# Moving the strided order of two block turns from VectorE to the engines that write their inputs

## The edit

x1 and p1_n are now written in the order (q k i) in which the turns read them. ScalarE's x1 therefore reads y2 with a step of four elements (16 bytes) and writes contiguously. GpSimd's p1_n reads p1 contiguously and writes with a step of 128 elements (512 bytes) in its innermost loop of four. The two turns on VectorE read and write contiguous rows. GpSimd's y3, which needs x1 in the plain order, reads x1 contiguously, and reads lr3 and writes y3 with a step of four elements.

```diff
-        p1_n, p1_t = sb("p1_n", [P, H, N]), sb("p1_t", [P, 4, H, 32])
+        p1_n, p1_t = sb("p1_n", [P, 4, H, 32]), sb("p1_t", [P, 4, H, 32])
@@ normalise2 (ScalarE)
-                    act.activation(x1[:, r % 3, :], y2[:, :], ACT.Identity, bias=ln2[:, 14:15],
-                                   scale=ln2[:, 13:14]).then_inc(x1_s, 1)
+                    act.activation(x1[:, r % 3, :].rearrange("p (q k i) -> p q k i", q=4, k=KT3),
+                                   y2[:, :].rearrange("p (k i q) -> p q k i", k=KT3, q=4), ACT.Identity,
+                                   bias=ln2[:, 14:15], scale=ln2[:, 13:14]).then_inc(x1_s, 1)
@@ turn_p1 (VectorE)
-                    dve.transpose(z1[:, :, :].rearrange("p h n -> p (h n)").rearrange("p (q k i) -> p q k i", q=4, k=H),
-                                  p1_n[:, :, :].rearrange("p k (i q) -> p q k i", q=4)).then_inc(p1b_s, 1)
+                    dve.transpose(z1[:, :, :].rearrange("p h n -> p (h n)"),
+                                  p1_n[:, :, :, :].rearrange("p q k i -> p (q k i)")).then_inc(p1b_s, 1)
@@ turn_x1 (VectorE)
-                    dve.transpose(x1_blocks[:, :].rearrange("p (q k i) -> p q k i", q=4, k=KT3),
-                                  x1[:, r % 3, :].rearrange("p (k i q) -> p q k i", k=KT3, q=4)).then_inc(x1b_s, 1)
+                    dve.transpose(x1_blocks[:, :], x1[:, r % 3, :]).then_inc(x1b_s, 1)
@@ normalise_p1 (GpSimd)
-                    pool.tensor_tensor(p1_n[:, :, :], p1[:, :, :], rden1[:, :].unsqueeze(2).broadcast_to([P, H, N]),
+                    pool.tensor_tensor(p1_n[:, :, :, :].rearrange("p q k i -> p k i q"),
+                                       p1[:, :, :].rearrange("p k (i q) -> p k i q", q=4),
+                                       rden1[:, :].unsqueeze(2).unsqueeze(3).broadcast_to([P, H, 32, 4]),
                                        ALU.mult).then_inc(p1_n_s, 1)
@@ residual3 (GpSimd)
-                    pool.tensor_tensor(y3[:, :], lr3[:, :], x1[:, r % 3, :], ALU.add).then_inc(y3_s, 1)
+                    pool.tensor_tensor(y3[:, :].rearrange("p (k i q) -> p q k i", k=KT3, q=4),
+                                       lr3[:, :].rearrange("p (k i q) -> p q k i", k=KT3, q=4),
+                                       x1[:, r % 3, :].rearrange("p (q k i) -> p q k i", q=4, k=KT3), ALU.add).then_inc(y3_s, 1)
```

## What the kernel has to compute

```python
mask = (adj > 0) | eye                      # layer 0
xl = (x @ W1).reshape(B, N, H, F)           # B = 128, N = 128, H = 4, F = 256
e = leaky_relu(asrc + adst); e = where(mask, e, NEG_INF)
attn = softmax(e, axis=1)                   # this is p1 in the kernel
h = elu(einsum('bsdh,bshf->bdhf', attn, xl) + b1)
h = gat_layer(h, mask, W2, ...)             # one head: p2
x1 = layernorm(x + h)                       # y2 -> x1
Wh = x1 @ W3                                # layer 1
attention = softmax(where(adj > 0, leaky(s_i + s_j), -9e15), axis=1)   # p3
out = layernorm(x1 + leaky(einsum('bij,bjf->bif', attention, Wh)))     # y3 -> out
```

## Where the time went without the edit

| | before |
|---|---|
| time, median of three runs | 2490.14 us |
| the profiled execution: its own time, its span | 2496.99 us, 2495.2 us |
| TensorE matmul busy | 2384.6 us (96%) |
| VectorE busy | 1826.1 us (73%) |
| ScalarE busy | 1787.6 us (72%) |
| GpSimd busy | 1640.9 us (66%) |
| mean granted TensorE clock | 0.985 of full speed |

### Its profile

The page is one execution under the profiler, slowest core; times in us unless marked ns, Lnnn a source line. Parts: engine busy times, 40 slices in busy tenths (PEclk is TensorE's granted clock), DMA queues, the critical chain, the costliest instruction groups (busy, mean ns, idle before and its releaser), DMA issues.

```text
span 2495.2 us, 57734 instructions
## 1 busy us (share of the span) xinstructions
PE 2384.6 (96%) x17280; PEld 2306.3 (92%) x17280; DVE 1826.1 (73%) x4738; ACT 1787.6 (72%) x4750; POOL 1640.9 (66%) x1545
## 2 busy tenths in 40 slices
PE   4999999999999999999999999999999999999994
PEld 3999999999999999999999999999999999999983
DVE  7677777777777777777777777777777777777773
ACT  3577777777777777777777777777777777777773
POOL 2666666666666666666666666766666666666751
PEclk7999999999999999999999999999999999999997
DMA  5344334333343343333334333434334433334331
GB/s 173 103 126 130 119 125 130 121 123 121 126 126 124 123 126 126 121 126 125 123 125 128 119 126 124 126 123 130 124 124 126 125 122 126 121 123 127 123 102 48
DMA packets 310727, 305.92 MB, mean 123 GB/s; under 512 B 28945, under 2 KB 209169, under 8 KB 310417
## 3 DMA queue, kind: packets, MB, share of 16 engines
q1 hardware_dynamic: 310416, 302.22, 38.2%
HBM read 201.06 MB, written 101.06 MB: 121 GB/s over the span
## 4 chain that ended last, share of the span: by engine, by line
POOL 50%; issue 47%; DVE 1%; POOLq 1%; ACT 0%; DMA 0%; SPq 0%; ACTq 0%
POOL xl_lo L1063 12%; POOL xt_lo L1005 6%; POOL y L1030 6%; POOL x_lo L1047 6%; POOL p_n L984 5%; POOL x_b L997 4%; POOL mask L1018 3%; POOL z L1011 2%; POOL p_lo L1055 2%; POOL mask L1022 1%; POOLq L172 1%; POOL z L1038 1%; DVE y L765 1%; POOL z L991 1%; DVE lr L765 0%
## 5 line engine op out<-in xcount | busy, mean ns | idle before, releaser
L376 PE MATMUL pair<-w_hi,ht_hi 128*128 128x258 f32 x2048 | 423.4, 288 | 1.3 <-DVE ht_lo L822 1.3
L376 PE MATMUL pair<-w_hi,ht_lo 128*128 128x258 f32 x2048 | 414.2, 284 | 0.0
L376 PE MATMUL pair<-w_lo,ht_hi 128*128 128x258 f32 x2048 | 413.5, 284 | 0.0
L376 PE MATMUL wide<-w_hi,xt_hi 128*128 128x344 f32 x1536 | 340.6, 330 | 32.6 <-DVE w_lo L748 11.8
L1038 POOL TENSOR_TENSOR z<-rows,mask 128x512 f32<-128x512 f32 x128 | 149.4, 1168 | 304.6 <-DMA rows<-att_d 304.6
L376 PE MATMUL wide<-w_lo,xt_hi 128*128 128x344 f32 x1536 | 330.5, 323 | 0.0
L1063 POOL TENSOR_TENSOR xl_lo<-xl,xl_hi 128x1024 fp32r<-128x1024 f32 x128 | 308.0, 2406 | 34.2 <-ACT xl_hi L571 34.1
L376 PE MATMUL wide<-w_hi,xt_lo 128*128 128x344 f32 x1536 | 329.7, 322 | 0.0
L376 PEld LDWEIGHTS pair<-w_hi,ht_hi 128*128 128x128 f32 x2048 | 318.4, 190 | 1.9 <-DVE x_lo L837 1.9
L376 PEld LDWEIGHTS pair<-w_hi,ht_lo 128*128 128x128 f32 x2048 | 318.8, 190 | 0.0
L376 PEld LDWEIGHTS pair<-w_lo,ht_hi 128*128 128x128 f32 x2048 | 318.2, 190 | 0.0
(11 more groups left out here) (112 smaller groups left out, 6510.7 us busy)
## 6 DMA issues: line engine op xcount, KB each, us to landing
xt<-in_x_t SPq DMA_DIRECT2D x128, 256.0 KB, 3.7
rows<-att_d SPq DMA_DIRECT2D x128, 256.0 KB, 3.4
p_d<-z SPq DMA_DIRECT2D x128, 256.0 KB, 3.7
x_in<-in_x SPq DMA_DIRECT2D x128, 256.0 KB, 3.9
p_t<-p_d SPq DMA_DIRECT2D x128, 256.0 KB, 2.8
x_d<-x_blocks SPq DMA_DIRECT2D x128, 256.0 KB, 2.0
x_t<-x_d SPq DMA_DIRECT2D x128, 256.0 KB, 2.8
out<-res SPq DMA_DIRECT2D x128, 256.0 KB, 3.1
```

What stands on the lines that cost most here:

```text
L376: mm = pe.matmul(d, lhs[a], rhs[b](ch), start=(k == 0 and n == 0), stop=(k == kts - 1 and n == 2), skip_group_check=True)
```

## Expected

It took the kernel to be bound by TensorE and an equally long layer 1 softmax loop through p1's turn. Per step -0.42 + 0.42 + 0.25 + 0.1 = +0.35 us, times 128 is +45 us: 2535 us, range 2474 to 2610 us.

## Measured

Slower: a run takes 0.88% more time than it did.

The kernel after the change takes 2513.52 us (median of four runs, 2512.16 to 2514.89), the kernel before 2490.03 us in the same comparison (2488.51 to 2491.02). The ratio is 1.0088 with a 95% interval of 1.0072 to 1.0103: the change makes the kernel slower by 23.5 us, or 0.18 us in each of its 128 steps. The forecast was 2535 us.

What follows compares the result with a forecast made beforehand.

Steps and rivals of the forecast that it cites:

- Two loops of nearly equal length, no slack for growth, little to win: TensorE's steady stretch and layer 1's softmax loop are equally long: no slack for growth, at most about 0.2 us per step won.
- The contiguous turn takes about 700 ns: VectorE's turn of p1, 1130 ns before, falls to about 700 ns on contiguous columns and gives back 0.42 us.
- x1 grows by 0.42 us and all of it lands on the loop by delaying the exponentials: ScalarE's x1, reading y2 every 16 bytes, goes from 812 to about 1230 ns; the exponentials behind it wait: +0.42 us.
- Only p1's turn is on the loop; x1's is beside it.: Of VectorE's two turns only p1's shortens the softmax loop, by 0.42 us; x1's turn was given no gain.
- p1_n grows by 0.25 us: GpSimd's p1_n, 1041 ns, scatters its writes 512 bytes apart: +0.25 us, all ahead of p1's turn.
- the way to the other side: Rival: ScalarE and GpSimd ignore order, loop shortens 0.42 us, TensorE harvests about 0.15 us a step: 2470 us; chance of faster 0.27.
- y3 grows by half and delays the statistics by 0.1 us: GpSimd's y3, 1295 ns, grows by half; some 0.4 us hidden, perhaps 0.1 to 0.2 us delays the layer-norm statistics.

## Review

### Why the prediction was right in its direction and wrong in its size

The main cause of the loss is one instruction. ScalarE's x1 has an access 16 bytes apart for each element and takes 1312 ns instead of 812. It stands ahead of x1's turn, whose result the DMA queue stores before it can go on to the load of x1, the load of rows2 and p1's store. In all kernels that were tried, the time followed the moment of x1's store. With this instruction alone put into the kernel before (the columns of x1 are then out of order for what follows), the time was 2554.14 us against 2495.07 us (ratio 1.0235, 1.0217 to 1.0252). With the full change and this instruction alone put back (out of order again), it was 2467.8 us, faster than before (ratio 0.989, 0.9873 to 0.9906). The full change lies between them because x1's turn, 0.40 us shorter, gives back most of what x1 takes: from the start of x1 to its store it is 1.98 us before, 2.47 us with ScalarE's instruction alone, and 2.09 us with the full change (medians of the steps between 300 and 2300 us).

- **Two loops of nearly equal length, no slack for growth, little to win.** This held. A lap through x1's and p1's stores was 18.52 us while TensorE was busy for 96% of the span. After the change the time shows as TensorE waiting for h: 27.2 us in place of 15.3 us between 300 and 2300 us. That at most about 0.2 us a step can be won held as well: with both turns shortened and x1 at its old length, 27 us were won, 0.21 us a step. But it was x1's store that had to leave earlier for it, not only p1's.
- **The contiguous turn takes about 700 ns.** Right: 711 ns, down from 1130 ns. The scaling from the 32-column turn was sound. The Trainium skill has a rule that bears on this, in "Advanced Engine Details and Errata", section "SBUF Cachelines": lines are 16 bytes, and an access pattern that needs a new line for each element pays a penalty. The trace agrees for VectorE (1130 to 711 ns) and for ScalarE (812 to 1312 ns).
- **x1 grows by 0.42 us and all of it lands on the loop by delaying the exponentials.** The growth was a little low, 0.50 us, and the exponentials did start later, by 0.38 us behind the start of x1 (median). But this isn't the way on which x1's length was paid. The exponentials, and p1's turn behind them, were later by as much with the whole of x1's half (x1, its turn and y3) as with ScalarE's instruction alone, p1's turn ending 5.35 us after the start of x1 in both, and 4.99 us before; the first kernel lost 0.13 us a step and the second 0.46 us. What differed was x1's store. A kernel that read y2 contiguously and stepped the writes of x1 instead took 1323 ns for it and 2511.72 us in all, so turning the instruction round is no way out.
- **"Only p1's turn is on the loop; x1's is beside it."** This is the step that failed, and it failed on both sides. Between p1's turn and its store stands the DMA queue, which takes its work one after another: x1's store, 2.0 us later the load that waits for it to land, then the load of rows2, then p1's store, 3.03 us after x1's store in the kernel before and 3.00 us with the change, in the steps shown. In the kernel before p1's turn ended 0.09 us after the queue was free. So p1's turn could give back almost nothing: with p1's half alone (p1_n and p1's turn, all about x1 as before) the kernel took 2494.18 us against 2492.87 us (ratio 1.0004, 0.999 to 1.0018), and its timeline has p1's store leave 0.29 us after the turn's end. Nor does p1's store alone carry the loop: with x1's half alone it left 3.29 us behind x1's store (median), held up by p1's turn, yet p1's load left 6.67 us behind x1's store, against 6.78 us before. And x1's turn, counted as zero, was the term that paid: with x1's half whole the ratio was 1.0063, with only ScalarE's part of it 1.0235. The difference, 0.0172 of 2490 us, is 43 us or 0.33 us a step, out of the 0.40 us by which this turn became shorter (y3, changed with it, showed no cost).
- **p1_n grows by 0.25 us.** Mis-sized: it grew by 0.095 us (1041 to 1136 ns). Writes 512 bytes apart with a contiguous read cost GpSimd little. Together with y3 this made the forecast twice too high. With the measured durations its own sum would read -0.42 + 0.50 + 0.10 = +0.18 us a step, just what was measured (23.5 us by 128). That agreement is chance: the -0.42 us stood for p1's turn, and what the runs found in its place is about -0.33 us for x1's turn. The upper end of the range doesn't follow from the sum either: with a whole microsecond for p1_n it gives 2631 us, not 2610 us; and the 2470 us of the way to the other side lies below the range. Neither bears on the outcome.
- **y3 grows by half and delays the statistics by 0.1 us.** It grew by a fifth (1295 to 1557 ns) and delayed nothing that shows: with y3 contiguous in the full change (which adds the columns of x1 in another order) the kernel took 2513.09 us, against 2513.52 us. The Trainium skill, in "GPSIMD Engine Reference", section "Performance pitfalls for Q7 kernels", puts a read with a step of over 8 bytes at half as much again per element, for kernels on GpSimd's Q7 cores. By that rule 1295 ns would become about 1940 ns, an estimate; the trace shows 1557 ns, with one stepped read, one contiguous read and a stepped write, and the measurement decides.

What stays open: between 300 and 2300 us the mean way from the start of x1 to its store grew by 0.10 us with the full change (1.98 to 2.08 us), which is x1's 0.50 us less the turn's 0.40 us, while the kernel lost 0.18 us a step. The two executions whose traces these are took 2496.99 and 2513.47 us, 0.13 us a step apart, so part of the gap is between executions; the other 0.03 to 0.08 us was not isolated. The exponentials start 0.4 us later behind nmax1, and on their way through h to TensorE no shorter turn makes up for it, so that way is a candidate. How x1's store governs p1's load is not shown either: with x1's half alone p1's store left later and landed sooner, 3.38 us from store to load instead of 3.73 us. That it stands behind the two loads ahead of it in the transfers as well is a guess that no run tested. The ratios of x1's half alone (1.0042 to 1.0083) and of the full change (1.0072 to 1.0103) overlap, so whether p1's half adds a little loss beside x1's isn't settled. Some steps of both kernels are longer because rows1 lands late from DRAM, and how much of x1's cost falls in those was not separated.

### What to carry to other kernels

Moving a stepped access from one engine to another moves its cost with it. Ask for each of the two instructions what stands right behind it: here VectorE's turn had one store waiting, ScalarE's x1 had the exponentials and the turn. When a shorter instruction feeds a DMA, look at what the queue issues ahead of that DMA; if it is held by another load that waits for its own store, the gain stops there, and the instruction worth shortening is the one that feeds the first store. Split such a change into its parts before judging it, and don't add the parts up: ScalarE's instruction alone cost 59 us, the p1 half alone nothing, and x1's quicker turn gave back about 43 us beside the slow ScalarE instruction; with ScalarE's instruction fast, both quicker turns together won only 27 us.

### What the runs showed of the hardware

- ScalarE pays nearly the same for a read 16 bytes apart (1312 ns) as for a write 512 bytes apart (1323 ns) of 128x512 f32; the contiguous instruction takes 812 ns.
- GpSimd cares much less for the order: +9 to 11% for a multiply whose writes lie 512 bytes apart (1041 ns to 1136 ns with the full change, 1156 ns with p1's half alone), +20% for an addition with one read and the write 16 bytes apart (1295 to 1557 ns).
- VectorE's transpose of 128x512 f32 takes 1130 ns when it reads 16 bytes apart and 711 ns contiguously.
- A DMA store that left the queue later was not later to land: with x1's half alone p1's store left 3.29 us behind x1's instead of 3.04 us, and the load that waits for its landing followed it after 3.38 us instead of 3.73 us (medians).
